# Position rows selected once per scene and spread by DMA, samples put out in column pairs, and the add of a unit on VectorE, in a sampled-spectrum convolution kernel

### Which function is being tuned?

```python
offset = conv2d(x, wp, 1) + bp[None, :, None, None]
p = p0[None] + p_n[None, :, None, None] + offset
qf = floor(p)
px = clip(p[..., :N], 0, Hp - 1)
py = clip(p[..., N:], 0, Wp - 1)
xo = g_lt * gather(qltx, qlty) + g_rb * gather(qrbx, qrby) + g_lb * gather(qltx, qrby) + g_rt * gather(qrbx, qlty)
return conv2d(xo, wc, 1, stride=KS)
...
real_13 = amp1 * cos(pha3) + eps
real_31 = amp3 * cos(pha1) + eps
xr = abs(irfft2(out_c))
return conv2d(xr, w0, s0 // 2) + b0
```

### Which lines change?

The selected coordinates of a scene are made once: one matmul per batch puts all 36 row coordinates (9 taps, 4 sides) and 9 column coordinates on partitions, and ScalarE and VectorE clean them with two operations. They are written to DRAM. For each unit two DMAs read one tap's rows back and broadcast them over 128 partitions of SBUF, into one of four buffers. VectorE now clamps with two operations from SBUF instead of one from PSUM, ScalarE reads SBUF too, and VectorE does the add that GpSimd did. The PSUM ring has 6 banks instead of 4. A finished batch is put out by 4 matmuls over column pairs instead of one per column, and by 2 DMAs instead of 1. A scene has 16 steps instead of 8, and 11 steps of the first pair's angle move from ahead of the units to between them.

```diff
-STEPS = {"l0": 1, "load": 1, "fft": 12, "off": 16, "amp": 11, "pha": 19, "scene": 8, "pre": 8, "back": 54}
+STEPS = {"l0": 1, "load": 1, "fft": 12, "off": 16, "amp": 11, "pha": 19, "scene": 16, "pre": 8, "back": 54}
...
-        scene = BATCHES[UNITS[min(units + AHEAD, len(UNITS) - 1)][0]][0]
+        scene = BATCHES[UNITS[min(units + AHEAD + LOADED, len(UNITS) - 1)][0]][0]
...
-            (("pha", 0), 6), (("off", 0, 0), 16), (("scene", 0, 0, 0), 8), (("pha", 0), 13)]
-WOVEN = [("off", 0, 1), ("scene", 0, 0, 1), ("scene", 0, 1, 0), ("scene", 0, 1, 1), ("amp", 1), ("pha", 1),
-         ("off", 1, 0), ("off", 1, 1), ("scene", 1, 0, 0), ("scene", 1, 0, 1), ("scene", 1, 1, 0), ("scene", 1, 1, 1),
+            (("pha", 0), 6), (("off", 0, 0), 16), (("scene", 0, 0, 0), 8), (("pha", 0), 2), (("scene", 0, 0, 0), 8)]
+WOVEN = [("scene", 0, 0, 1), ("pha", 0), ("off", 0, 1), ("scene", 0, 1, 0), ("scene", 0, 1, 1), ("amp", 1),
+         ("off", 1, 0), ("scene", 1, 0, 0), ("scene", 1, 0, 1), ("pha", 1), ("off", 1, 1), ("scene", 1, 1, 0),
+         ("scene", 1, 1, 1),
          ("pre", 0), ("back", 0), ("pre", 1), ("back", 1)]
...
-RING = 4
+RING = 6
 AHEAD = 2
+LOADED = 4
 FIELD_DMAS = 5
+SPREAD_STEP = 11
+ROWS_Q = 4 * TAPS
+ROWS_S = 5 * TAPS
...
+        field = [sb(f"field{i}", [128, IPX], BF16) for i in range(2)]
+        rows_s = sb("rows_s", [128, 2, NMAX])
+        spread = sb("spread", [128, LOADED, 2, NMAX])
...
-            def unit(s):
-                size = columns(UNITS[s][0])[1]
-                for _ in range(2):
-                    evacuated(pool, fill())
-                group = s // ROUND
-                wait(pool, folded, group - 1)
-                wait(pool, summed, s)
-                added[0] = s + 1
-                nc.gpsimd.tensor_tensor(sums[:, group % 2 * ROUND + s % ROUND, 0:size],
-                                        weight_y[:, s % (AHEAD + 1), 0, 0:size],
-                                        weight_y[:, s % (AHEAD + 1), 1, 0:size], ALU.add).then_inc(summed, 1)
-
-            program(stage, unit=unit)
...
+                    for _ in range(SPREAD_STEP - 7):
+                        yield
+                    for part in range(PARTS):
+                        n = PARTS * i + part
+                        size = columns(n)[1]
+                        sp.wait_ge(rows_ready, n + 1)
+                        sp.dma_start(rows_d[n, :, 0:size], rows_s[0:ROWS_S, n % 2, 0:size]).then_inc(rows_out[n % 2], 16)
+                        yield
...
+            def load_spread(s):
+
+                i, tap = UNITS[s]
+                size = columns(i)[1]
+                if tap == 0:
+                    sp.wait_ge(rows_out[i % 2], 16 * (i // 2 + 1))
+                if s >= LOADED:
+                    sp.wait_ge(clamp_a_ready, s - LOADED + 1)
+                    sp.wait_ge(relu_ready, 2 * (s - LOADED) + 2)
+                of_x = rows_d[i, 0:ROWS_Q, 0:size].rearrange("(g t) n -> t g n", t=TAPS)[tap]
+                sp.dma_start(spread[:, s % LOADED, 0, 0:size], of_x.unsqueeze(1).broadcast_to([4, ROWS_X, size]))\
+                    .then_inc(spread_in[s % LOADED], 16)
+                sp.dma_start(spread[:, s % LOADED, 1, 0:size],
+                             rows_d[i, ROWS_Q + tap:ROWS_Q + tap + 1, 0:size].broadcast_to([128, size]))\
+                    .then_inc(spread_in[s % LOADED], 16)
+
             def unit(s):
+                if s == 0:
+                    for n in range(AHEAD + LOADED):
+                        load_spread(n)
+                if s + AHEAD + LOADED < len(UNITS):
+                    load_spread(s + AHEAD + LOADED)
                 for i in closes(s):
                     scene, w0, w1 = BATCHES[i]
                     th, br, b = SCENES[scene]
                     sp.wait_ge(samp_ready, i + 1)
-                    sp.dma_start(samp_d[th, br, b, :, w0 * C:w1 * C], samp_s[:, i % 2, 0:(w1 - w0) * C])\
-                        .then_inc(samp_out[i % 2], 16)
+                    for half, (lo, hi) in enumerate(((w0, w0 + 4), (w0 + 4, w1))):
+                        sp.dma_start(samp_d[th, br, b, :, lo * C:hi * C],
+                                     samp_s[half * H:(half + 1) * H, i % 2, 0:(hi - lo) * C])\
+                            .then_inc(samp_out[i % 2], 16)
...
+                    for _ in range(SPREAD_STEP - 2):
+                        yield
+                    i = SCENES.index((th, br, b))
+                    pe.wait_ge(scene_in[i], 16 * FIELD_DMAS)
+                    for part in range(PARTS):
+                        n = fill()
+                        bank = free(pe, n)
+                        lo, size = columns(PARTS * i + part)
+                        nc.tensor.matmul(bank[:, 0:size], row_sel[:, :], field[i % 2][0:ONE_ROW + 1, lo:lo + size],
+                                         start=True, stop=True).then_inc(ring_full[n % RING], 1)
                         yield
...
-            def place(s, axis):
-
-                i, tap = UNITS[s]
-                th, br, b = SCENES[BATCHES[i][0]]
-                lo, size = columns(i)
-                px = field[th][br][0:ONE_ROW + 1, b * IPX + lo:b * IPX + lo + size]
-                if axis == 0:
-                    pe.wait_ge(scene_in[BATCHES[i][0]], 16 * FIELD_DMAS)
-                    wait(pe, clamp_a_ready, s - 1)
-                    wait(pe, clamp_b_ready, s - 1)
-                    nc.tensor.matmul(ps_x[s % 2][:, 0:size], x_sel[:, tap * 128:(tap + 1) * 128], px,
-                                     start=True, stop=True).then_inc(px_full, 1)
-                else:
-                    wait(pe, relu_ready, 2 * s)
-                    nc.tensor.matmul(ps_y[:, 0:size], y_sel[:, tap:tap + 1].broadcast_to([ONE_ROW + 1, 128]), px,
-                                     start=True, stop=True).then_inc(py_full, 1)
...
-                for w in range(w1 - w0):
-                    ins = nc.tensor.matmul(bank[0:H, w * C:(w + 1) * C], samp_t[0:ROUND * C, w * H:(w + 1) * H],
+                for w in range(4):
+                    parts = 2 * H if w0 + 4 + w < w1 else H
+                    ins = nc.tensor.matmul(bank[0:parts, w * C:(w + 1) * C],
+                                           samp_t[0:ROUND * C, w * 2 * H:w * 2 * H + parts],
                                            fold[0:ROUND * C, :], start=True, stop=True)
...
+                    for _ in range(SPREAD_STEP - 7):
+                        yield
+                    for part in range(PARTS):
+                        n, m = fill(), PARTS * i + part
+                        bank = full(act, n)
+                        size = columns(m)[1]
+                        wait(act, rows_out[m % 2], m // 2 * 16)
+                        nc.scalar.activation(rows_s[0:ROWS_S, m % 2, 0:size], bank[0:ROWS_S, 0:size], ACT.Relu)\
+                            .then_inc(relu_rows, 1)
+                        yield
...
-                act.wait_ge(clamp_a_ready, s + 1)
-                steps = clamp_x[:, s % (AHEAD + 1), 1, 0:size]
-                link(nc.scalar.activation(steps, ps_x[s % 2][:, 0:size], ACT.Relu, bias=y_bias[:, 2:3], scale=-1.0))
+                act.wait_ge(spread_in[s % LOADED], 32 * (s // LOADED + 1))
+                position, steps = spread[:, s % LOADED, 0, 0:size], clamp_x[:, s % (AHEAD + 1), 1, 0:size]
+                link(nc.scalar.activation(steps, position, ACT.Relu, bias=y_bias[:, 2:3]))
                 nc.scalar.activation(steps, steps, ACT.Relu, bias=ones[:, 0:1], scale=-1.0).then_inc(clamp_b_ready, 1)
 
-                act.wait_ge(py_full, s + 1)
                 wait(act, summed, s - AHEAD)
                 for j in range(2):
-                    nc.scalar.activation(weight_y[:, s % (AHEAD + 1), j, 0:size], ps_y[:, 0:size], ACT.Relu,
-                                         bias=y_bias[:, j:j + 1]).then_inc(relu_ready, 1)
+                    nc.scalar.activation(weight_y[:, s % (AHEAD + 1), j, 0:size], spread[:, s % LOADED, 1, 0:size],
+                                         ACT.Relu, bias=y_bias[:, j:j + 1]).then_inc(relu_ready, 1)
 
             def copy_out(i):
-                size = columns(i)[1]
+                _, w0, w1 = BATCHES[i]
                 act.wait_ge(folded, (i + 1) * ROUNDS)
-                cp(samp_t[0:ROUND * C, 0:size], ps_acc[0:ROUND * C, 0:size]).then_inc(acc_copied, 1)
+                pairs = samp_t[0:ROUND * C, :].rearrange("p (w half h) -> p half w h", half=2, h=H)
+                for half, (lo, hi) in enumerate(((0, 4), (4, w1 - w0))):
+                    ins = cp(pairs[:, half, 0:hi - lo],
+                             ps_acc[0:ROUND * C, lo * H:hi * H].rearrange("p (w h) -> p w h", h=H))
+                ins.then_inc(acc_copied, 1)
 
             def put_out(i):
                 _, w0, w1 = BATCHES[i]
 
-                wait(act, samp_out[i % 2], i // 2 * 16)
+                wait(act, samp_out[i % 2], i // 2 * 32)
                 n = fill()
                 bank = full(act, n)
```

(141 more changed lines are left out.)

6 lines of the change are left out of this document (2 added, 4 removed).

### What does the profiler show before the change?

How to read it: one execution, slowest core, us unless ns; L and a number is a source line. 1 busy time by engine, 2 the same in 40 slices (tenths; PEclk the granted TensorE clock), 3 DMA queues, 4 the chain that set the end, 5 groups by cost and what they waited for, 6 DMA issues and landing times.

```text
span 1475.1 us, 17899 instructions; the slowest of 8 cores (1469.6 to 1475.1 us)
## 1 busy us (share of the span) xinstructions
PE 1276.8 (87%) x5766; PEld 663.7 (45%) x5766; DVE 778.9 (53%) x1292; ACT 816.6 (55%) x1484; POOL 346.7 (24%) x307
## 2 busy tenths in 40 slices
PE   4673997779999999977776989999999699999958
PEld 2641453334445455433333444565455255545544
DVE  6546337776764343567773466545244454444442
ACT  2444665456666576545544566666366466666622
POOL 2000212222334222222221222222132232322300
PEclk9796999998999999999997999999999899999979
DMA  5300000000000000000002000000000200000000
GB/s 130 96 12 8 1 14 9 5 7 8 2 4 2 1 14 2 13 9 8 9 2 65 13 2 2 2 3 2 23 2 2 57 3 2 2 2 4 2 13 23
DMA packets 18054, 21.43 MB, mean 15 GB/s; under 512 B 10110, under 2 KB 15026, under 8 KB 17836
## 3 DMA queue, kind: packets, MB, share of 16 engines
q1 hardware_dynamic: 17964, 20.29, 5.4%
HBM read 10.03 MB, written 8.14 MB: 12 GB/s over the span
## 4 chain that ended last, share of the span: by engine, by line
PE 64%; DVE 13%; ACT 10%; issue 7%; DMA 3%; POOL 2%; SPq 1%; POOLq 0%; DVEq 0%; ACTq 0%
PE ring L862 20%; PE ring L865 19%; PE ps_acc L830 5%; ACT early L1071 4%; PE ring L696 3%; PE ps_y L818 3%; DVE early L1402 3%; ACT early L1065 2%; PE ps_x L814 2%; POOL early L488 2%; DVE early L1386 2%; PE ring L797 2%; PE ring L841 2%; DMA u<-samp_d 2%; DVE place_a L1332 1%
## 5 line engine op out<-in xcount | busy, mean ns | idle before, releaser
L488 POOL TENSOR_TENSOR early<-early 128x392 f32<-128x392 f32 (+1 forms) x288 | 330.2, 1147 | 1062.1 <-DVE early L1402 1061.8
L1402 DVE SCALAR_TENSOR_TENSOR early<-early,ring 128x392 f32<-128x392 f32 (+1 forms) x576 | 327.4, 576 | 428.4 <-PE ring L865 389.2
L862 PE MATMUL ring<-early,tab 128*128 128x392 f32 (+1 forms) x1152 | 512.5, 526 | 0.0
L865 PE MATMUL ring<-early,tab 128*128 128x392 f32 (+1 forms) x1152 | 497.9, 514 | 0.0
L1065 ACT ACTIVATE early<-ps_x,y_bias 128x392 f32<-128x392 f32 (+1 forms) x288 | 172.5, 599 | 424.9 <-DVE early L1386 422.4
L1071 ACT ACTIVATE early<-ps_y,y_bias 128x392 f32<-128x392 f32 (+1 forms) x576 | 308.3, 584 | 3.6 <-POOL early L488 3.1
L865 PEld LDWEIGHTS ring<-early,tab 128*128 128x128 f32 x1152 | 222.5, 193 | 183.7 <-issue 66.0
L862 PEld LDWEIGHTS ring<-early,tab 128*128 128x128 f32 x1152 | 208.6, 197 | 149.4 <-issue 147.0
L1386 DVE TENSOR_SCALAR early<-ps_x 128x392 f32<-128x392 f32 (+1 forms) x288 | 165.7, 576 | 67.5 <-PE ps_x L814 60.8
L1066 ACT ACTIVATE early<-early,ones 128x392 f32<-128x392 f32 (+1 forms) x288 | 182.4, 633 | 9.4
L818 PE MATMUL ps_y<-field,x_sel_p 82*128 82x392 bf16 (+1 forms) x288 | 100.1, 347 | 100.9 <-ACT early L1071 100.5
(11 more groups left out here) (165 smaller groups left out, 780.0 us busy)
## 6 DMA issues: line engine op xcount, KB each, us to landing
field<-pieces_s SPq DMA_DIRECT2D x32, 57.1 KB
point_d<-u SPq DMA_DIRECT2D x4, 406.0 KB, 3.2
u<-point_d SPq DMA_DIRECT2D x4, 406.0 KB
u<-samp_d SPq DMA_DIRECT2D x8, 203.0 KB
u<-in_x SPq DMA_DIRECT2D x2, 784.0 KB, 8.0
x_d<-u SPq DMA_DIRECT2D x1, 1568.0 KB, 8.1
u<-x_d SPq DMA_DIRECT2D x4, 392.0 KB, 5.9
out<-u SPq DMA_DIRECT2D x16, 98.0 KB, 2.2
```

The costliest lines, as they stand in the source:

```text
L488: nc.gpsimd.tensor_tensor(sums[:, group % 2 * ROUND + s % ROUND, 0:size], weight_y[:, s % (AHEAD + 1), 0, 0:size], weight_y[:, s % (AHEAD ...
L862: nc.tensor.matmul(bank[:, 0:size], tab[:, scene, 0, j * 128:(j + 1) * 128], clamp_x[:, s % (AHEAD + 1), 0, 0:size], start=True, stop=False)
L865: nc.tensor.matmul(bank[:, 0:size], tab[:, scene, 1, j * 128:(j + 1) * 128], clamp_x[:, s % (AHEAD + 1), 1, 0:size], start=False, stop=True)\
L1402: v.scalar_tensor_tensor(rows, rows, 1.0, bank[:, 0:size], ALU.min, ALU.mult)\
```

### How fast was the old version?

| | before |
|---|---|
| median of 3 runs | 1475.77 us (1473.63 to 1483.01) |
| profiled execution | 1476.87 us, span 1475.1 us |
| TensorE matmul busy | 1276.8 us (87%) |
| VectorE busy | 778.9 us (53%) |
| ScalarE busy | 816.6 us (55%) |
| GpSimd busy | 346.7 us (24%) |
| DMA moved | 21.43 MB |
| granted TensorE clock, mean of the core | 0.945 |

### What happened to the run time?

New time over old: 0.953, so faster.

Over four runs each, the median fell from 1479.39 to 1410.26 us. The ratio is 0.953, with a 95% interval of 0.9474 to 0.9586, so the change takes 69 us (4.7%) away. The profiled execution of the kernel after took 1404.97 us (span 1403.2). Some executions show the cores of one die at a lower clock and take longer; the medians and ratios here leave them out.

What follows compares the result with a forecast made beforehand. TensorE was taken to bound most units, VectorE the rest. From 1475.8 us, 60 for issue time and 10 for angle steps came off and 5 for the row path came on: 1411 us, range 1360 to 1475.

Steps and rivals of the forecast that it cites:

- Six tenths of 98 us: Two position matmuls leave every unit, 0.34 us of TensorE issue each unit, 98 us over 288; six tenths counted: 60 us.
- Where the gain would lie: Units where little else is woven in gain; at 700 to 800 us VectorE gets 21 us more, so nothing is won.
- VectorE at 2.9 us a unit: VectorE's five operations in a unit, each bounded by 0.58 us, come to 2.9 us instead of 1.7.
- The move of the add priced as VectorE time alone: VectorE takes over each unit's add from GpSimd, counted among its five operations at up to 0.58 us.
- Transfers hidden: Each unit's 401 KB of transfers takes 1.8 us, asked for four units ahead, so it costs no time.
- 225 GB/s at full share: DMA rate for the units' transfers, taken from a share of 0.12 at 27 GB/s.
- Start of the units: The kernel before was taken to work through its 288 units from about 290 to 1405 us.
- -10 and +5 us: Eleven angle steps moved under the units save perhaps 10 us; row selection with its DRAM trip costs perhaps 5.

### Why was the prediction right, and where its steps missed?

The forecast was 1411 us, faster; the measured median is 1410.3. That the kernel would be faster, and mainly by TensorE's issue time, was foreseen. That the two numbers agree within 1 us is luck: several steps missed, in opposite directions.

**The main cause.** The kernel got faster mainly because two bf16 position matmuls of 0.17 us each left TensorE in each of 288 units. With that load alone put back, waiting for nothing and used by nobody, the kernel took 1456.0 us: 46 of the 69 us. The other condition is that the add of a unit's two products is on VectorE and GpSimd silent. With the add back on GpSimd the kernel took 1462.7 us, so 52 of the 69 us are lost. The two numbers overlap (they add up to more than the 69 us), so neither is a share of the whole beside the other.

**Six tenths of 98 us, the size of the main term: 60 us.** The prediction took 98 us of issue time from TensorE and counted six tenths of it, because VectorE bounds the rest. As a mechanism this held in the main, but the size was 46 us. Of what is missing, 35 us are idle time of TensorE that the load put back only filled (220.9 us without it, 185.6 with it), 24 of them the wait for VectorE's add ahead of the weighted sums (86 against 62). Another 16 us the prediction didn't have: with the load back the granted clock was 0.940 instead of 0.926, and the other matmuls took 16.5 us less.

**Where the gain would lie: missed.** The prediction gave nothing to stretches where VectorE is busiest. The fourth eighth of the units (36 units), where VectorE was busiest before, shows the opposite. Times between the starts of adds 36 units apart, in us, last column to the last add:

```
before                     175  151  176  192  151  155  145  124
after                      137  156  155  135  148  165  131  155
two matmuls put back       148  162  159  142  156  167  142  157
```

The fourth eighth fell from 192 to 135 us, and stays at 142 with the two matmuls put back: their issue time explains 7 of its 57 us. Putting the load back costs 2 to 11 us in every eighth. The order of the woven work moved as well, so an eighth is not the same work before and after. The last one is 31 us longer and has 711 matmuls in place of 469. In the fourth, VectorE was busy 123.8 of 193 us before and 118.2 of 135 after; less its operations of 36 units (1.73 and 2.53 us a unit) that leaves about 61 us of woven work before and 27 after (an estimate). Much of the fourth eighth's gain can thus be work that went to other eighths. How the remaining 23 us (69 - 46) split between the removed wait for ScalarE, which was 100.9 us ahead of the second position matmul, the new order, the deeper ring and the column pairs stays open; with the ring at four banks the kernel took 1417.4 us, and with one put-out matmul a column 1417.6, not clearly more than 1410.3.

**VectorE at 2.9 us a unit: too high.** The five operations measured 2 x 0.573 + 0.426 + 0.373 + 0.582 = 2.53 us. The clamps were taken at the price of one that reads PSUM (0.58); from SBUF they are shorter.

**The move of the add priced as VectorE time alone: missed.** The prediction counted 288 adds as load on VectorE and saw nothing that the move gives. With the add on GpSimd the second clamp operation took 754 ns instead of 373, the first 493 instead of 426, and VectorE was busy 972.5 us against 977.0 us with the add on it: the add on GpSimd takes nothing off VectorE once the clamps read SBUF. It is also longer, 1.23 us instead of 0.58 ahead of a weighted sum, and TensorE's wait there grew from 86 to 131 us. In the kernel before, whose clamp reads PSUM and whose TensorE has two matmuls more in a unit, the same move changed nothing (1477.1 against 1476.3 us). Which of the two differences makes the move worth 52 us is not shown, as no run separates them. The Trainium skill, "VectorE: DVE Perf Modes", section "Why PSUM operands drop a tier", ties VectorE's two-port mode to operands in SBUF. The rows fit: from 392 to 448 columns the second clamp from SBUF grows by 29 ns (365 to 394), the old one from PSUM by 60 (561 to 621).

**Transfers hidden: mostly.** The positions come in time, but with the transfers cut to 4 of 128 partitions the kernel took 1390.3 us, so the traffic costs 20 us that the prediction put at nothing. Most of it is two reloads of sampled values that VectorE waits for: 38.8 us against 21.0 on the slowest cores, 32.6 against 21.8 in the mean of eight. The waits for the positions, 11 us in all, stand at the first three units, which are uncut in both kernels. The traffic was also somewhat dearer than the prediction's 225 GB/s at full share: 142.22 MB in 51.7% of 1403.2 us is 196 GB/s.

**Start of the units: missed.** The prediction put the first units at 290 us and counted -10 and +5 us for the moved angle steps and the row path. The first product stood at 136.7 us and came at 146.8: +10 us in place of -5. The row path was near: the selection starts at 133.6 us, the rows go to DRAM from 135.5, the first spread arrives at 145.8, and the product follows the selection by 13.2 us, where it followed the first position matmul (130.9) by 5.8. The missed term is the -10. TensorE's first work for the units waits 24.8 us for the scene's field from DMA in both kernels, and began 2.7 us later: the angle steps moved under the units brought nothing forward.

In sum, -60 -10 +5 = -65 was forecast, and the profiles show -82 in the stage, the traffic's cost included, and +10 at the start.

### What carries over to other kernels?

Before an operation's source moves from PSUM to SBUF, look at what GpSimd runs beside it. A part that is neutral alone can be what the other part depends on, so undo each part by itself, and ask what else differs between the two kernels before the gain is put down to one cause. A saved matmul is worth its issue time only where TensorE doesn't wait right after it; put the load back without its waits and the share that counts is measured directly. Here a queue that became half full delayed two rare reloads and not the steady ones, so look for the reloads that the woven order waits on.

### What did the runs show of the hardware?

A stall of TensorE can cost more than its length. In the kernel after, TensorE waited 5.19 us for an add and started again at 597.16 us. Stretches of that kernel (busy us and instructions of PE, PEld, DVE, ACT, POOL; granted clock; DMA share; GB/s):

```profile
592.00:597.00 5.00, 0.00 (x0) 0.00 (x0) 4.81 (x7) 3.20 (x5) 0.00 (x0) 0.86 0.39 88
597.00:602.00 5.00, 4.84 (x11) 1.95 (x12) 3.32 (x5) 3.24 (x4) 0.00 (x0) 0.50 0.66 99
602.00:610.00 8.00, 8.00 (x27) 4.37 (x27) 7.52 (x13) 6.08 (x13) 0.00 (x0) 0.97 0.47 93
```

After the wait the granted clock is 0.50, the lower of its two levels (1.2 GHz), and the products take about twice their time (1.70 us a pair against 0.92) until about 602 us. Half of the 4.84 busy us, some 2.4 us, is an estimate of what that adds to a wait of 5. It fits the means: 0.945 granted before, 0.926 after and 0.915 with the add on GpSimd, whose waits ahead of the weighted sums were 12, 86 and 131 us; other waits changed too, so that this is an agreement and no proof.

GpSimd's add took 1014 ns in the median and slowed VectorE's operations on SBUF before the change too: the woven TENSOR_TENSOR of 32 x 1624 took 2563 ns with GpSimd's adds about and 1834 ns without them. That fits VectorE's busy time, which rose by only 124.5 us when 167.8 us of adds came to it in the kernel before (778.9 to 903.4). The clamp that reads PSUM was not touched: 576 ns with GpSimd's adds, 575 without.
